# Three 3x3 convolutions composed into one 7x7 kernel, with the sums of tap products shared out anew

## The chip, the cores and the metric

One core of one Trainium2 chip runs the program. The metric is device microseconds of one launch; three runs of the kernel before gave 525.26, 525.75 and 525.93, median 525.75. The engines are called as the profile calls them: PE is TensorE (PEld its weight loads), DVE is VectorE, ACT is ScalarE, POOL is GpSimd, SP the engine whose queue issues the DMAs.

## The reference

The input is 8 images of 32 channels and 64 x 64 pixels, float32. Both layers normalize per channel (32 groups of one channel), add a branch, and keep the residual.

```
x = x + L0(gn(x))            # adaptive 3x3 aggregation
x = x + conv3x3(conv3x3(conv3x3(gn(x), w1), w2), w3)     # 32 -> 64 -> 64 -> 32 channels, zero padding, no bias

L0(x): gate = softmax over 4 of (gate_w x + gate_b);  v = value_w x
       theta, raw_base, raw_hyp = geom_w x + geom_b       # 4 each
       kern[r, s] = exp(-(pu/sig_u)^2 - (ps/sig_s)^2)     # 9 taps s, rotated by theta, widths from softplus
       w = gate * kern, normalized over r and s
       agg[r, c] = sum over the 9 taps of w[r, s] * v[c] shifted by s;  out = pw_w agg + pw_b
```

No nonlinearity stands between the three convolutions, so away from the image's edge they are one linear map with a 7x7 kernel. At the edge they are not: each of the three pads its own input with zeros.

## The kernel before

Partitions hold 4 quarters of an image's rows times 32 channels; free dimension: 16 rows of 64 pixels. Images run through a software pipeline, and the order on each engine is written out by hand as a list of calls; semaphores tie the engines together. Each engine takes its list strictly in order.

**First layer, image i.** VectorE takes the statistics of `xraw` (`gn1_stats`), TensorE sums them over the quarters (`gn1_sums`), VectorE and GpSimd (`gn1_rstd`, a power) make scale and shift, ScalarE writes the normalized image twice: `xc` (`norm1`) and `xn` with a border (`norm1_padded`), whose halo rows SP copies. GpSimd adds opposite neighbours of `xn` (`pair_sum`, L2014, 4 per image), which makes 5 taps of 9, since opposite taps share a weight. TensorE multiplies `xc` by the geometry weights (`geometry`, L456), and VectorE and ScalarE turn that into tap weights (`tap_weights`, 29 small VectorE steps L974 to L1061 and 12 of ScalarE). TensorE transposes the taps to pixel-major (`values`, L474; 10 units per image: 2 halves of 5 taps, two PSUM banks), VectorE multiplies each unit by its weight (`mult`, L1093, 2048 elements, into `prod`). A half's five products are then summed: 4 additions, each given by the table `SUMS` to G (GpSimd, L1998), V (VectorE, L1103) or T (TensorE, which adds while it transposes back, `transpose_sums`, L489). ScalarE copies the sums out, TensorE applies the pointwise weights (L504), VectorE adds bias and input (`residual`, L1122).

**Second layer, image i.** Statistics as before (`gn2_*`), then `y`, split into a high and a low part (ScalarE `split_high`, VectorE `split_low`, L1136), copied by SP into `xq`, where four neighbouring rows stand on four groups of partitions. The first two convolutions run as three products of high and low parts each, in 32-bit "r" format (L415); their outputs are copied out again as high (ScalarE) and low parts. The third runs in full float32 on two 64-column halves of the array (L423). `result` (VectorE, L1144) adds the residual, which SP has copied into `x2r`.

The work of the second layer on image i-1 or i-2 fills TensorE's queue between the value transposes of image i. A value transpose waits for the product two units before it; a product waits for its value transpose and for the buffer it overwrites.

Of the kernel before, what the change touches and what calls it, by code (L numbers as in the profile page):

```python
# [5 lines left out]
F32 = mybir.dt.float32  # L6
F32R = mybir.dt.float32r
# [4 lines left out]
P = 128  # L12
IMAGES, C, H, W = 8, 32, 64, 64
G = 4
# [6 lines left out]
PW = W + 2  # L21
GEO = G * 4 * R
# [22 lines left out]
SUMS = [("GTTT", "GTTT"), ("GGVT", "GVVT")] + [("GGVV", "GVVT")] * (IMAGES - 2)  # L45
# [4 lines left out]
CHUNKS = ([(1, 8 * n, 8) for n in range(4)]  # L50
          + [(2, 0, 7), (2, 7, 7), (2, 14, 7), (2, 21, 6), (2, 27, 6)]
          + [(3, 0, 8), (3, 8, 8)])
N_CHUNK = len(CHUNKS)
TERMS = {1: 3, 2: 6, 3: 6}


TILES = (((0, 1), (1, 1)), ((0, 0), (1, 2)))
CONV_TERMS = [(n, term) for n, (layer, _, _) in enumerate(CHUNKS) for term in range(TERMS[layer])]
N_SPLIT, N_MID = 4, 9

LOW_V = [()] * (IMAGES - 1) + [tuple(range(N_SPLIT))]
# [5 lines left out]
def conv_l0_l1_kernel(nc, x, geo_w, geo_bias, val_w, pw_t, pw_b, w1, w2, w3, ident, sel_quarter,  # L67
                      masks, consts, out):
    ctx = ExitStack()
    with ctx:  # L70
# [20 lines left out]
        neg_i = sb("neg_i", [P, P], F32R)  # L91
        NC = (3 + 6) * P
        wc_hi = sb("wc_hi", [P, NC], F32R)
        wc_lo = sb("wc_lo", [P, NC], F32R)
        w3_sb = sb("w3_sb", [P, 9 * P])
# [17 lines left out]
        w_stage = prod[:, 4, 0:NC]  # L113
        agg = sb("agg", [P, G, BANK])

        x2 = sb("x2", [P, 4, 4, W])
        x2r = sb("x2r", [P, H // 4, W])
        st2 = sb("st2", [P, 2, 6])
        mv2 = sb("mv2", [P, 2])
        gn2 = sb("gn2", [P, 8])  # L120

        y = sb("y", [P, 2, 2, K8, PW])
        y_hi, y_lo = y[:, 0].bitcast(F32R), y[:, 1]

        xq = sb("xq", [P, 2, H // 2 + 2, PW], F32R)
        xq_hi, xq_lo = xq[:, 0], xq[:, 1]
        c1_hi = sb("c1_hi", [P, H // 2 + 2, PW], F32R)
        c1_lo = sb("c1_lo", [P, H // 2 + 2, PW], F32R)
        c2 = sb("c2", [P, H // 2 + 1, PW])

# [9 lines left out]
        w3_in = sem("w3_in")  # L140
        w_high = sem("w_high")
        w_low = sem("w_low")
        neg_ready = sem("neg_ready")
# [23 lines left out]
        x2r_in = sem("x2r_in")  # L167
        gn2_v = sem("gn2_v")
        gn2_pe = sem("gn2_pe")
        gn2_pow = sem("gn2_pow")  # L170
        y_done = sem("y_done")
        y_hi_done = sem("y_hi_done")
        y_lo_done = sem("y_lo_done")
        xq_in = [sem(f"xq_in_{g}") for g in range(G)]
        conv_done = sem("conv_done")
        hi_done = sem("hi_done")
        neg_done = sem("neg_done")
        lo_v = sem("lo_v")
        lo_a = sem("lo_a")
        out_done = sem("out_done")  # L180
        out_st = sem("out_st")

        N_FRONT_CONSTS, N_BACK_CONSTS = 4, 4
        N_PADS_V, N_PADS_P = 8, 6 * 2 + 2 + 2 * 2
# [27 lines left out]
        def lows(who, j, n):  # L212

            mine = [[(c in LOW_V[i]) == (who == "V") for c in range(N_SPLIT)] for i in range(j + 1)]
            return sum(sum(m) for m in mine[:j]) + sum(mine[j][:n])

        def wait_lows(eng, j, n):
            for who, s in (("V", lo_v), ("A", lo_a)):
                if lows(who, j, n):
                    eng.wait_ge(s, lows(who, j, n))  # L220

        def conv_bank(j, n):
            return conv_ps[(N_CHUNK * j + n) % N_CONV]

        def conv_cols(n):
            return CHUNKS[n][2] * W

        def split_parts(j, n):

            layer, j0, m = CHUNKS[n]  # L230
            ps = conv_bank(j, n)[:, 0:conv_cols(n)].rearrange("p (j w) -> p j w", w=W)
            if layer == 1:
                rows = slice(1 + j0, 1 + j0 + m)
                return [(ps, c1_hi[:, rows, 1:1 + W], c1_lo[:, rows, 1:1 + W])]
            half = [(0, P, 0, m)]
            if j0 == 0:
                half = [(MID, P, 0, 1), (0, P, 1, m)]
            if j0 + m == H // 2 + 1:
                half = [(0, MID, m - 1, m), (0, P, 0, m - 1)]
            return [(ps[a:b, q:r], c2[a:b, j0 + q:j0 + r, 1:1 + W], None)  # L240
                    for a, b, q, r in half]
# [4 lines left out]
        def _(sp):  # L246
# [4 lines left out]
            def load_x(j):  # L251
# [5 lines left out]
                if j == 0:  # L257
                    for dst, src in ((sel1_sb, sel_quarter), (val_w_sb, val_w), (geo_w_sb, geo_w),
                                     (geo_bias_sb, geo_bias)):
                        sp.dma_start(dst[:, :], src).then_inc(front_consts_in, 16)  # L260
                    for dst, src in ((consts_sb, consts), (ident_sb, ident), (pw_t_sb, pw_t), (pw_b_sb, pw_b)):
                        sp.dma_start(dst[:, :], src).then_inc(back_consts_in, 16)
                    for dst0, src, n in ((0, w1, 3), (3, w2, 6)):
                        sp.dma_start(w_stage[:, dst0 * P:(dst0 + n) * P], src).then_inc(weights_in, 16)
                    sp.dma_start(w3_sb[:, :], w3).then_inc(w3_in, 16)
# [9 lines left out]
            def by_slots(i, g):  # L275
                if g == 0:
                    wait(y_lo_done, i + 1)
                    if i >= 1:
                        wait(conv_done, N_CHUNK * (i - 1) + 4)
                for s in range(4):  # L280
                    j0 = (2, 1, 1, 0)[s] + K8 * g
                    sp.dma_start(xq[C * s:C * s + C, :, j0:j0 + K8, :].bitcast(F32),  # L282
                                 y[C * g:C * g + C, :, (s + 1) % 2, :, :]).then_inc(xq_in[g], 16)

            def by_quads(i):
                wait(x2_done, 2 * i + 2)
                if i >= 1:
                    wait(out_st, 64 * i)
                for g in range(G):
                    for s in range(4):  # L290
                        sp.dma_start(x2r[C * s:C * s + C, 4 * g:4 * g + 4, :],
                                     x2[C * g:C * g + C, s, :, :]).then_inc(x2r_in, 16)

            def store(j):
                wait(out_done, 2 * j + 2)
                for s in range(4):
                    dst = out[j, :, :, :].rearrange("c (q s) w -> c q s w", s=4)[:, :, s, :]
                    sp.dma_start(dst, x2r[C * s:C * s + C, :, :]).then_inc(out_st, 16)

            load_x(0)  # L300
            halo(0)
            load_x(1)
            halo(1)
            load_x(2)
            by_quads(0)
# [6 lines left out]
            halo(3)  # L312
# [3 lines left out]
            by_slots(1, 3)  # L316
            store(0)
            by_quads(1)
            load_x(4)
            by_slots(2, 0)  # L320
            by_slots(2, 1)
            halo(4)
            by_slots(2, 2)
            store(1)
            by_slots(2, 3)
            by_quads(2)
            load_x(5)
            halo(5)
# [3 lines left out]
            by_slots(3, 3)  # L332
            store(2)
            by_quads(3)
            load_x(6)
            halo(6)
            by_slots(4, 0)
            by_slots(4, 1)
            by_slots(4, 2)
            store(3)  # L340
            by_slots(4, 3)
            by_quads(4)
# [3 lines left out]
            by_slots(5, 2)  # L346
            halo(7)
            by_slots(5, 3)
            store(4)
            by_quads(5)  # L350
# [5 lines left out]
            by_quads(6)  # L356
# [5 lines left out]
            by_quads(7)  # L362
            store(7)
            wait(out_st, 16 * 4 * IMAGES)

        def conv_operands(n, term):
            layer, j0, m = CHUNKS[n]
            t, dx = term // 3, term % 3
            cols = slice(dx, dx + W)
            if layer == 1:  # L370
                rows, hi, lo, first = slice(1 + j0, 1 + j0 + m), xq_hi, xq_lo, 0
            else:
                rows, hi, lo, first = slice(j0 + t, j0 + t + m), c1_hi, c1_lo, 3
            return first + term, hi[:, rows, cols], lo[:, rows, cols]

        def lo_needed(n):
            layer, j0, m = CHUNKS[n]
            return min(4, (j0 + m - 1) // 8 + 1)

        @block.tensor  # L380
        def _(pe):
            def conv_term(j, k):
                n, term = CONV_TERMS[k]
                bank = conv_bank(j, n)
                if term == 0:

                    before = N_CHUNK * j + n - N_CONV
                    if before >= 0:
                        pj, pn = divmod(before, N_CHUNK)
                        if pn < N_SPLIT:  # L390
                            wait_lows(pe, pj, pn + 1)
                        elif pn < N_MID:
                            pe.wait_ge(hi_done, N_MID * pj + pn + 1)
                        else:
                            pe.wait_ge(out_done, 2 * pj + pn - N_MID + 1)
                    if n < 4:
                        for g in range(G):
                            if g <= n + 1 and (g == n + 1 or n == 0):
                                pe.wait_ge(xq_in[g], 64 * (j + 1))
                    elif n < N_MID:  # L400
                        wait_lows(pe, j, lo_needed(n))
                    else:
                        pe.wait_ge(hi_done, N_MID * j + (7 if n == N_MID else 9))
                        if j == 0 and n == N_MID:
                            pe.wait_ge(w3_in, 16)
# [1751 lines left out]
```

## Time and profile before

| | us |
|---|---|
| median of 3 runs | 525.75 |
| profiled execution, first to last instruction | 521.9 |
| PE busy | 461.2 (88%) |
| DVE busy | 396.1 (76%) |
| ACT busy | 189.2 (36%) |
| POOL busy | 187.5 (36%) |

The busy times are means over stages that differ: PE is idle for much of the first 100 us and full after that. In the chain of work that ended last PE has 70%, DVE 11%, issue 8%, POOL 4%, ACT 3%. A matmul on float32 data stands as two records in the trace.

### The profile page before, as it was taken

To read this page: it belongs to the slowest core of one execution; us is meant where nothing else is said; L and a number is where in the kernel's file an instruction comes from. 1 tells how busy PE (TensorE), PEld (TensorE's weight loads), DVE (VectorE), ACT (ScalarE), POOL (GpSimd) and SP (SyncE) were. 2 spreads that over 40 slices of the span, in tenths; PEclk is the share of its full clock that TensorE was granted. 3 is DMA by queue.
4 is the path that set the end of the run, shared out by engine and by line. 5 is a ranking of instruction groups with operands and counts; after the bars stand their busy time and mean duration, and the time that the engine had idled before them with its cause. 6 is when DMAs were issued, how large, how long until landed. Compare 5 with 4: busy or idle time off the path is not lost.

```text
span 521.9 us, 6931 instructions
## 1 busy us (share of the span) xinstructions
PE 461.2 (88%) x2543; PEld 338.6 (65%) x2543; DVE 396.1 (76%) x536; ACT 189.2 (36%) x337; POOL 187.5 (36%) x93
## 2 busy tenths in 40 slices
PE   1347594799999999999998999899999999999995
PEld 1247383757854887488756885689558846884871
DVE  2598988999999999888898999899898994121101
ACT  3522420474145415461427234731554132430210
POOL 2152807712692163218370447054641720000000
PEclk9999785799999999999999999999999999999999
DMA  5100002520008210541072102711271017108201
GB/s 156 41 2 4 0 1 80 117 55 22 20 6 195 52 40 2 130 112 52 5 173 67 48 5 52 167 28 41 52 160 42 1 37 171 40 1 187 58 3 41
DMA packets 38225, 32.22 MB, mean 62 GB/s; under 512 B 24112, under 2 KB 28720, under 8 KB 38192
## 3 DMA queue, kind: packets, MB, share of 16 engines
q1 hardware_dynamic: 38192, 31.77, 25.7%
q8 instruction: 21, 0.34, 0.3%
q14 instruction: 12, 0.10, 0.1%
HBM read 5.66 MB, written 4.19 MB: 19 GB/s over the span
## 4 chain that ended last, share of the span: by engine, by line
PE 70%; DVE 11%; issue 8%; POOL 4%; ACT 3%; SPq 2%; DMA 2%; DVEq 0%; POOLq 0%; ACTq 0%
PE conv_ps L415 35%; PE conv_ps L423 14%; PE agg_ps L489 9%; PE val_ps L474 5%; DVE prod L1093 5%; PE geo_ps L456 3%; PE pw_ps L504 2%; POOL prod L1998 2%; SPq L282 2%; PE conv_ps L437 1%; POOL xs L2014 1%; DMA xq<-y 1%; DVE prod L1103 1%; DVE y L1136 1%; DMA xraw<-in_x 1%
## 5 line engine op out<-in xcount | busy, mean ns | idle before, releaser
L1093 DVE TENSOR_TENSOR prod<-val_ps,tapw 128x2048 f32<-128x2048 f32 x80 | 180.5, 2283 | 5.9 <-PE val_ps L474 4.8
L1998 POOL TENSOR_TENSOR prod<-prod 128x2048 f32<-128x2048 f32 x23 | 105.3, 4579 | 128.8 <-DVE prod L1093 128.8
L415 PE MATMUL conv_ps<-c_hi,wc_hi 128*128 128x448 f32 (+1 forms) x240 | 91.8, 382 | 0.7 <-ACT c_lo L1726 0.7
L423 PE MATMUL conv_ps<-c,w_sb 128*64 128x512 f32 x384 | 89.7, 602 | 0.0
L2014 POOL TENSOR_TENSOR xs<-xn 128x1024 f32<-128x1024 f32 x32 | 71.0, 2226 | 52.1 <-DMA xn<-xn 21.3
L415 PE MATMUL conv_ps<-c_hi,wc_lo 128*128 128x448 f32 (+1 forms) x240 | 86.3, 359 | 0.0
L415 PE MATMUL conv_ps<-c_lo,wc_hi 128*128 128x448 f32 (+1 forms) x240 | 86.2, 359 | 0.0
L489 PEld LDWEIGHTS agg_ps<-ident_sb,prod 128*128 128x128 f32 x480 | 59.0, 151 | 23.0 <-issue 13.2
L489 PE MATMUL agg_ps<-ident_sb,prod 128*128 128x128 f32 x480 | 67.2, 290 | 6.0 <-DVE prod L1103 4.4
L415 PE MATMUL conv_ps<-xq,wc_hi 128*128 128x512 f32 x192 | 64.0, 414 | 5.1 <-DMA xq<-y 3.0
L1103 DVE TENSOR_TENSOR prod<-prod 128x2048 f32<-128x2048 f32 x27 | 61.6, 2286 | 0.4
L1718 ACT ACTIVATE c<-conv_ps 64x64 f32<-64x64 f32 (+3 forms) x56 | 22.6, 417 | 101.9 <-PE conv_ps L415 101.8
L474 PE MATMUL val_ps<-ident_sb,xs 128*128 128x128 f32 x256 | 43.3, 297 | 13.8 <-DVE prod L1093 13.4
L423 PEld LDWEIGHTS conv_ps<-c,w_sb 128*64 128x64 f32 x384 | 24.7, 135 | 43.5 <-issue 43.4
L1697 ACT ACTIVATE agg<-agg_ps 128x512 f32<-128x512 f32 x64 | 37.2, 593 | 40.3 <-PE agg_ps L489 39.6
L415 PEld LDWEIGHTS conv_ps<-c_hi,wc_hi 128*128 128x128 f32 x240 | 45.4, 189 | 8.6 <-issue 5.0
L474 PEld LDWEIGHTS val_ps<-ident_sb,xs 128*128 128x128 f32 x256 | 33.6, 155 | 23.9 <-DVE prod L1093 17.4
L415 PEld LDWEIGHTS conv_ps<-xq,wc_hi 128*128 128x128 f32 x192 | 33.8, 189 | 22.0 <-issue 9.6
L415 PEld LDWEIGHTS conv_ps<-c_hi,wc_lo 128*128 128x128 f32 x240 | 45.2, 188 | 3.0
L415 PEld LDWEIGHTS conv_ps<-c_lo,wc_hi 128*128 128x128 f32 x240 | 45.4, 189 | 2.6
L1144 DVE TENSOR_TENSOR x2r<-conv_ps,x2r 128x512 f32<-128x512 f32 x16 | 11.0, 687 | 36.7 <-PE conv_ps L423 36.7
L415 PE MATMUL conv_ps<-xq,wc_lo 128*128 128x512 f32 x96 | 38.4, 400 | 0.0
(109 smaller groups left out, 456.7 us busy)
## 6 DMA issues: line engine op xcount, KB each, us to landing
xq<-y SPq DMA_DIRECT2D x128, 132.0 KB, 2.6
xraw<-in_x SPq DMA_DIRECT2D x32, 128.0 KB, 2.7
x2r<-x SPq DMA_DIRECT2D x128, 32.0 KB, 1.8
out_y<-x2r SPq DMA_DIRECT2D x32, 128.0 KB, 2.8
w_sb<-in_w SPq DMA_DIRECT2D x1, 576.0 KB, 5.0
xn<-xn SPq DMA_DIRECT2D x16, 24.8 KB, 1.8
prod<-in_w SPq DMA_DIRECT2D x1, 384.0 KB, 4.0
prod<-in_w SPq DMA_DIRECT2D x1, 192.0 KB, 2.5
```

What stands on the lines that cost most here:

```text
L415: mm = nc.tensor.matmul(bank[:, 0:conv_cols(n)], weights, lo if part == 1 else hi, start=term == part == 0, stop=final and part == 2)
L423: mm = nc.tensor.matmul(bank[MID * rows:MID * rows + MID, :], w3_sb[:, at:at + MID], src, start=term == 0, stop=final)
L456: mm = nc.tensor.matmul(geo_ps[:, k * GEO:(k + 1) * GEO], xc[:, i % 2, k * P:(k + 1) * P], geo_w_sb[:, :], start=k == 0, stop=k == K8 - 1, ...
L474: mm = nc.tensor.matmul(val_ps[u % 2][:, kk * P:(kk + 1) * P], src, ident_sb[:, :], is_transpose=True, start=kk == 0, stop=kk == KK - 1, s ...
L489: mm = nc.tensor.matmul(agg_ps[n % N_AGG][:, kk * P:(kk + 1) * P], product(i, TAPS * h + b)[:, at0:at0 + P], ident_sb[:, :], is_transpose= ...
L1093: v.tensor_tensor(dst, val.unsqueeze(2).to_broadcast([P, B, R, C]), wgt.unsqueeze(3).to_broadcast([P, B, R, C]), ALU.mult).then_inc(mult_d ...
L1103: v.tensor_tensor(product(i, TAPS * h + a), product(i, TAPS * h + a), product(i, TAPS * h + b), ALU.add).then_inc(add_v, 1)
L1144: v.tensor_tensor(x2r[:, 8 * n:8 * n + 8, :], ps, x2r[:, 8 * n:8 * n + 8, :], ALU.add).then_inc(out_done, 1)
L1697: s.activation(agg[:, n % G, :], agg_ps[n % N_AGG][:, :], ACT.Copy).then_inc(agg_sb, 1)
L1718: op = s.activation(hi, src, ACT.Copy)
L1998: p.tensor_tensor(product(i, TAPS * h + a), product(i, TAPS * h + a), product(i, TAPS * h + b), ALU.add).then_inc(add_g, 1)
L2014: p.tensor_tensor(xs[:, n], xn[:, a[0], a[1]], xn[:, b[0], b[1]], ALU.add).then_inc(pairs_done, 1)
```

## The change

1. The weights of the three convolutions are loaded raw and composed on the chip: TensorE turns w2 and w1 (`turn`), multiplies w3 by w2 (`first_weights`, 55 matmuls) and that by w1 (`second_weights`, 161 matmuls, on two halves of the array's rows); ScalarE copies each step out (`take_turn`, `take_first`, `take_second`). This stands in the queues among the first layer's work on images 0 and 1.
2. The second layer is then 60 steps per image (`conv_term`): two banks, each one half of the columns; per bank 14 main steps (7 columns of the kernel, two groups of four input rows), 7 row corrections for the image's top and bottom line, 6 column corrections and 3 corner corrections. Each step is two float32 matmuls, one for each 64 columns of the array.
3. The residual is put into the centre tap: the kernel's middle column is increased by the standard deviation times the identity (`centre_weights`, VectorE, one small step per image), and the result adds the mean (`result`, now ScalarE). The splitting into high and low parts, the copies between the convolutions and the copies of `x2` by SP (`by_quads`) are gone; `xq` has two buffers.
4. `SUMS` gives GpSimd 6 of an image's 8 additions where it gave 3, VectorE 1 where it gave 4, TensorE 1 as before (from image 2 on).
5. The order of the calls on every engine is written anew.

```diff
-SUMS = [("GTTT", "GTTT"), ("GGVT", "GVVT")] + [("GGVV", "GVVT")] * (IMAGES - 2)
+SUMS = [('GTTT', 'GTTT'), ('GGGT', 'GGVT'), ('GGGT', 'GGVG'), ('GGGT', 'GGVG'), ('GGGT', 'GGVG'), ('GGGT', 'GGVG'), ('GGGT', 'GGVG'), ('GGGT', 'GGVG')]
+CONV = ([("main", t, dx) for dx in DX_ORDER for t in range(2)] + [("rows", 0, dx) for dx in range(MAIN)]
+        + [("cols", t, n) for n in range(3) for t in range(2)] + [("corner", 0, n) for n in range(3)])
...
+            def first_weights(n):
+                if n == 0:
+                    pe.wait_ge(turned, 2)
...
+                    mm = nc.tensor.matmul(conv_ps[n % N_CONV][:, to:to + m * C], w2_sb[:, 2 * b2 + a2 if a2 < 2 else 6 + b2, :],
+                                          w3_sb[:, b:b + m, 2 - a, :], start=k == 0,
+                                          stop=k == len(terms) - 1, skip_group_check=True)
...
+            def second_weights(n, part):
...
+                if n >= 1 and part == 0:
+                    pe.wait_ge(kb_done, all_taken(n))
...
+                        mm = nc.tensor.matmul(conv_ps[half][:, to * C:(to + m) * C], w[rows, 4 * b + half + a, :],
+                                              v_sb[rows, e, at * C:(at + m) * C], start=part == seg == 0, stop=last,
+                                              skip_group_check=True)
...
             def conv_term(j, k):
...
+                for half in range(2):
+                    part = slice(2 * C * half, 2 * C * half + 2 * C)
...
+                    if kind == "main":
+                        cols = slice(m + b * W // 2, m + b * W // 2 + W // 2)
+                        w = wmid[:, j % 2, t, :] if m == MAIN // 2 else kb[:, t, LEFT + m, :]
+                        mm = nc.tensor.matmul(bank[part, :], w, src[:, every, cols], start=n == 0, stop=False)
...
+            def centre_weights(i):
+                dve.wait_ge(gn2_pow, i + 1)
...
+                v.scalar_tensor_tensor(wmid[:, i % 2, :, :], centre_sb[:, :, :], gn2[:, i, 4:5],
+                                       kb[:, :, LEFT + MAIN // 2, :], ALU.mult, ALU.add).then_inc(wmid_done, 1)
...
+            def result(j, b):
+                act.wait_ge(conv_done, 2 * j + b + 1)
...
+                s.activation(outb[:, j % 2, :, b * W // 2:(b + 1) * W // 2],
+                             conv_ps[b][:, :].rearrange("p (q w) -> p q w", w=W // 2), ACT.Identity,
+                             bias=gn2[:, j, 0:1]).then_inc(out_done, 1)
```

The order on TensorE at the program's start, in the kernel before: the sums of the first group norm (`geo_ps<-mv`, `geo_ps<-gn`), the geometry and the first value transposes.

```order
L515 MATMUL geo_ps<-mv,sel_sb 128x1
L519 MATMUL geo_ps<-gn,sel_sb 128x1
L456 MATMUL geo_ps<-geo_w_sb,xc 128x64 x8
L474 MATMUL val_ps<-ident_sb,xc 128x128 x4
L515 MATMUL geo_ps<-mv,sel_sb 128x1
```

The same place now (`w_in` are the raw weights, L375 is `first_weights`, in groups of five matmuls; one more group follows the last row, then the second sum of the group norm, then five groups, and then the geometry).

```order
L355 MATMUL conv_ps<-ident_sb,w_in 64x128 x3
L358 MATMUL conv_ps<-ident_sb,w_in 64x64 x3
L362 MATMUL agg_ps<-ident_sb,w_in 128x128 x3
L454 MATMUL pw_ps<-ident_sb,val_w_sb 128x128
L525 MATMUL geo_ps<-mv,sel_sb 128x1
L375 MATMUL conv_ps<-w_sb 128x96
L375 MATMUL conv_ps<-w_sb 128x32
L375 MATMUL conv_ps<-w_sb 128x96 x2
L375 MATMUL conv_ps<-w_sb 128x32
```

The turning of the weights, which waits for their loads, now stands ahead of the first group norm's sum, and the composition's first step between that sum and the next.

The order on VectorE from the first product of image 4, in the kernel before (`prod<-val_ps,tapw` are the products, L1122 the residual and L1128 the statistics of image 3).

```order
L1093 TENSOR_TENSOR prod<-val_ps,tapw 128x2048
L1122 SCALAR_TENSOR_TENSOR x<-pw_ps,pw_b_sb,xraw 128x4x64 x2
L1093 TENSOR_TENSOR prod<-val_ps,tapw 128x2048
L1122 SCALAR_TENSOR_TENSOR x<-pw_ps,pw_b_sb,xraw 128x4x64 x2
L1093 TENSOR_TENSOR prod<-val_ps,tapw 128x2048
L1128 BN_STATS st<-x 128x6
```

The same now, from the third product of image 4 (`geo`, `ch` and `small` are the tap weights of image 5: L954 to L966 do what L977 to L989 did).

```order
L951 TENSOR_TENSOR geo<-geo_ps,geo_bias_sb 128x512
L1063 TENSOR_TENSOR prod<-val_ps,tapw 128x2048
L954 TENSOR_SCALAR ch<-geo 128x128
L956 TENSOR_REDUCE small<-geo 128x32
L959 TENSOR_SCALAR ch<-ch 128x128
L962 TENSOR_TENSOR ch<-geo,small 128x128
L966 SCALAR_TENSOR_TENSOR ch<-ch,geo 128x128
L1063 TENSOR_TENSOR prod<-val_ps,tapw 128x2048
L969 SCALAR_TENSOR_TENSOR ch<-ch 128x128
```

The tap weights of the odd image have moved between the products of the even one; they stood behind the ninth product before.

The order on GpSimd for images 4 and 5, in the kernel before, from the second addition of image 4 (`prod<-prod` are additions of products, `xs<-xn` pair sums).

```order
L1998 TENSOR_TENSOR prod<-prod 128x2048
L1988 TENSOR_TENSOR gn<-gn 128x1
L1984 TENSOR_TENSOR gn<-gn 128x1
L2014 TENSOR_TENSOR xs<-xn 128x1024 x2
L1998 TENSOR_TENSOR prod<-prod 128x2048
L2014 TENSOR_TENSOR xs<-xn 128x1024 x2
L1998 TENSOR_TENSOR prod<-prod 128x2048 x2
```

And now, from the first addition of image 4.

```order
L1864 TENSOR_TENSOR prod<-prod 128x2048 x3
L1880 TENSOR_TENSOR xs<-xn 128x1024
L1864 TENSOR_TENSOR prod<-prod 128x2048
L1880 TENSOR_TENSOR xs<-xn 128x1024
L1864 TENSOR_TENSOR prod<-prod 128x2048
L1880 TENSOR_TENSOR xs<-xn 128x1024 x2
L1864 TENSOR_TENSOR prod<-prod 128x2048 x5
```

Ten additions stand within this stretch, where there were four, or five with the one ahead of the rows shown; the last of each image's waits for VectorE's one addition.

## Rows read from the trace of the kernel before

**Rows 1.** Table of stretches (us; busy, instructions; granted clock, DMA share, GB/s)

```profile
core 0 of [0], span 521.9 us
core 0: us, PE busy (x) PEld busy (x) DVE busy (x) ACT busy (x) POOL busy (x), PEclk, DMA share, GB/s
0.00:32.00 32.00, 7.98 (x33) 6.98 (x33) 16.06 (x54) 12.11 (x19) 6.22 (x26) 1.00 0.27 80
32.00:129.00 97.00, 71.67 (x416) 58.62 (x417) 87.50 (x111) 35.74 (x63) 44.74 (x18) 0.86 0.15 35
129.00:341.00 212.00, 206.60 (x1173) 148.80 (x1172) 192.69 (x258) 90.86 (x162) 94.35 (x36) 1.00 0.30 71
```

**Rows 2.** VectorE in order of time (start, us, instruction): four tap products

```profile
31.87 2.29 DVE L1093 TENSOR_TENSOR prod<-val_ps,tapw 128x2048 f32<-128x2048 f32 x1
...
128.89 2.28 DVE L1093 TENSOR_TENSOR prod<-val_ps,tapw 128x2048 f32<-128x2048 f32 x1
...
340.76 4.49 DVE L1093 TENSOR_TENSOR prod<-val_ps,tapw 128x2048 f32<-128x2048 f32 x2
...
431.68 2.29 DVE L1093 TENSOR_TENSOR prod<-val_ps,tapw 128x2048 f32<-128x2048 f32 x1
```

**Rows 3.** Groups by line (busy us, mean ns; idle before, releasers)

```profile
L1093 DVE TENSOR_TENSOR prod<-val_ps,tapw 128x2048 f32<-128x2048 f32 x80 | 180.5, 2283 | 5.9 <-PE val_ps L474 4.8 <-POOL prod L1998 0.3
L1998 POOL TENSOR_TENSOR prod<-prod 128x2048 f32<-128x2048 f32 x23 | 105.3, 4579 | 128.8 <-DVE prod L1093 128.8
...
L2014 POOL TENSOR_TENSOR xs<-xn 128x1024 f32<-128x1024 f32 x32 | 71.0, 2226 | 52.1 <-DMA xn<-xn 21.3 <-PE val_ps L474 20.5 <-ACT xn L1635 10.2
...
L1103 DVE TENSOR_TENSOR prod<-prod 128x2048 f32<-128x2048 f32 x27 | 61.6, 2286 | 0.4
...
L1122 DVE SCALAR_TENSOR_TENSOR x<-pw_ps,pw_b_sb,xraw 128x256 f32<-128x256 f32 x32 | 13.9, 477 | 20.4 <-DMA x2r<-x 17.7 <-PE pw_ps L504 2.7
...
L1144 DVE TENSOR_TENSOR x2r<-conv_ps,x2r 128x512 f32<-128x512 f32 x16 | 11.0, 687 | 36.7 <-PE conv_ps L423 36.7
...
L1136 DVE TENSOR_TENSOR y<-y 128x1024 fp32r<-128x1024 f32 x8 | 10.6, 1330 | 3.6 <-ACT y L1713 3.6
```

**Rows 4.** VectorE and GpSimd in order of time, at three places

```profile
20.63 0.28 DVE L1013 TENSOR_TENSOR ch<-ch,geo 128x128 f32<-128x128 f32 x1
...
53.78 4.38 POOL L2014 TENSOR_TENSOR xs<-xn 128x1024 f32<-128x1024 f32 x2 [5.30 <-PE val_ps L474]
54.15 2.15 DVE L1011 TENSOR_TENSOR ch<-ch,geo 128x128 f32<-128x128 f32 x1 [0.39 <-ACT geo L1667]
56.22 2.08 DVE L1013 TENSOR_TENSOR ch<-ch,geo 128x128 f32<-128x128 f32 x1
...
149.83 4.56 POOL L1998 TENSOR_TENSOR prod<-prod 128x2048 f32<-128x2048 f32 x1
151.56 2.29 DVE L1093 TENSOR_TENSOR prod<-val_ps,tapw 128x2048 f32<-128x2048 f32 x1 [0.35 <-PE val_ps L474]
153.76 1.70 DVE L1136 TENSOR_TENSOR y<-y 128x1024 fp32r<-128x1024 f32 x1
```

**Rows 5.** Chain that ended last (start, us): the last image's convolution

```profile
478.84 26.56 PE conv_ps L415 x126
505.40 10.56 PE conv_ps L423 x48
```

**Rows 6.** TensorE in order of time: sixteen geometry records; two 64-column weight loads

```profile
316.02 1.90 PE L456 MATMUL geo_ps<-geo_w_sb,xc 128*128 128x64 f32 x16
...
470.01 0.14 PEld L423 LDWEIGHTS conv_ps<-c,w_sb 128*64 128x64 f32 x2 [0.29 <-issue]
```

**Rows 7.** Head: weight loads' issue and landing (KB, us), TensorE's first work

```profile
6.35 0.91 SPq L264 DMA_DIRECT2D prod<-in_w  x2
6.62 0.56 PE L515 MATMUL geo_ps<-mv,sel_sb 128*128 128x1 f32 x2 [6.62 <-DVE mv L908]
11.94 3.68 PE L456 MATMUL geo_ps<-geo_w_sb,xc 128*128 128x64 f32 x16 [3.61 <-ACT xc L1628]
...
prod<-in_w SPq DMA_DIRECT2D x1, 384.0 KB, 4.0
```

More of the change, by code:

```diff
@@ L139, in conv_l0_l1_kernel @@
         weights_in = sem("weights_in")
[L140 to L143, printed above, removed]
+        first_pe = sem("first_pe")
+        v_out = sem("v_out")
+        turn_pe = sem("turn_pe")
+        turned = sem("turned")
+        centre_done = sem("centre_done")
+        rows_pe = [sem(f"rows_pe_{n}") for n in range(2)]
+        kb_done = sem("kb_done")
         pads_v = sem("pads_v")
@@ L210, in left, with taken, placed, all_taken @@
             return [0] + [b for (a, b), who in zip(ADDS, SUMS[i][h]) if who == "T"]
[L212 to L241, printed above, removed]
+        def taken(n):
+            return sum(len(placed(i)) for i in ROWS2[n])
+        def placed(i):
+            if LEFT <= i < LEFT + MAIN:
+                return [(kb[C * s:C * s + C, t, :, C * r:C * r + C], s) for t in range(2) for r in range(2)
+                        for s in range(4) if 4 * t + s - r == i - LEFT]
+            side = 0 if i < LEFT else 1
+            r, s = EDGE[i][0], 1 + EDGE[i][1]
+            return [(kt[C * s:C * s + C, side, :, C * r:C * r + C], s)]
+        def all_taken(n):
+            return sum(taken(m) for m in range(n))
         block = ctx.enter_context(nc.Block())
@@ L601, in _ @@
             transpose_sums(1, 7)
-            convs(0, 16, 18)
+            pointwise(1, 1)
+            gn2_sums(1, 0)
+            gn2_sums(1, 1)
+            convs(0, 0, 5)
+            gn1_sums(3, 0)
+            convs(0, 5, 7)
+            gn1_sums(3, 1)
+            convs(0, 7, 11)
+            geometry(3)
+            convs(0, 11, 13)
             values(2, 2)
-            pointwise(1, 1)
-            convs(0, 18, 21)
+            convs(0, 13, 15)
             values(2, 3)
-            convs(0, 21, 28)
+            convs(0, 15, 28)
@@ L699, in _ @@
-            convs(2, 10, 14)
-            take_high(2, 3)
+            pointwise(3, 1)
+            gn2_sums(3, 0)
+            gn2_sums(3, 1)
+            convs(2, 0, 6)
+            gn1_sums(5, 0)
+            convs(2, 6, 9)
+            gn1_sums(5, 1)
+            convs(2, 9, 13)
             values(4, 2)
-            convs(2, 14, 19)
+            convs(2, 13, 15)
+            geometry(5)
             values(4, 3)
-            convs(2, 19, 22)
-            pointwise(3, 1)
-            convs(2, 22, 26)
+            convs(2, 15, 22)
@@ L1370, in _ @@
             tap_weights(4, 5)
+            residual(3, 0)
             tap_weights(4, 6)
+            gn2_stats(3, 0)
             tap_weights(4, 7)
```

1417 lines of the change are left out of this document (633 added, 784 removed).

## The prediction

> **What bounds the kernel now.** I read the table of stretches first [rows 1], then VectorE's order of time for the marks between them [rows 2], the groups by line for the price of each operation [rows 3], and the order of time of VectorE and GpSimd side by side [rows 4]. The reader is to see four stretches. Up to the first tap product at 31.87 it is a chain of small steps. From 32 to 129 VectorE is busy 87.50 of 97 us and TensorE waits. From 129 to 341, images 2 to 5, both are full: TensorE 206.60 of 212, VectorE 192.69. After the last product at 431.68 TensorE works off the convolutions of two images. So the loop has two near-equal owners, 106 us for a pair of images, and what is taken from TensorE pays only as far as VectorE gets shorter too.
>
> The rows that decide are [rows 4]. Two GpSimd pair sums run from 53.78 to 58.16. The two VectorE steps issued there, L1011 and L1013, take 2.15 and 2.08 us; the same L1013 took 0.28 for image 0, at 20.63. Each ends as one GpSimd instruction ends. At 153.76 L1136 sits until the GpSimd add begun at 149.83 is over (154.39), and so lasts 1.70, against 1.33 on average [rows 3]. A tap product, which reads PSUM, runs through the same add at its usual 2.29 (151.56). So an operation of VectorE with its data in SBUF and a GpSimd operation exclude each other, and VectorE's queue stands meanwhile. In this kernel it costs little: GpSimd's 23 adds fall under products, residuals and statistics.
>
> **The change, part by part.**
>
> TensorE, convolutions. Removed per image: 126 + 48 matmul records, 26.56 + 10.56 = 37.1 us where they stand alone [rows 5]. Added: 56 matmuls of 64 columns by 512, two records each, as L423: 112 x 10.56/48 = 24.6 us. Beside them 64 small ones (32, 16 and 1 columns), 128 records. No row has one. Bounds: 0.07 each, the pitch of a 64-column weight load (two in 0.14), and 0.12, the geometry's record with twice the weight columns (1.90/16) [rows 6]; below, nothing, if they hide in their neighbour's columns. I take 0.07, since they load 64 columns: 9.0 us. Sum 33.6 against 37.1: 3.5 us per image less, bounds 24.6 to 40.
>
> VectorE. Per image before: 192.69/4 = 48.2 us. Three of four adds go to GpSimd (3 x 2.29 = 6.9 [rows 3]); the low split (1.3) and two results (2 x 0.69) leave, the residual is two operations instead of four of 0.48 (about 0.5 less); one small operation for the centre tap comes (0.3). That leaves 38.4, 77 per pair.
>
> GpSimd. Six adds per image instead of three: 6 x 4.58 = 27.5, with four pair sums of 2.2 some 37 us per image, 75 per pair, each in VectorE's way. And VectorE's order changes: the tap weights of the odd image now stand between the products of the even one (order above), just where the even image's adds run. I walked one pair through both queues with the durations of [rows 3]; a GpSimd instruction that follows the one before directly lets one VectorE operation in between, as at 56. Even image: the add of units 2 and 3 starts under L959, which waits 4.5; the next add follows at once, L962 waits 4.6; then 2.4 behind the first add of the second half (L985), 4.5 behind the next (L990), 4.3 behind the last (L1014). The first add hides under products. Odd image: three adds hide under products; 4.4 on the second group norm's small step (L892), 2.2 on the centre tap (L1105), 4.5 on L959 of the next image's taps, and three pair sums one after the other, 6.4 together. Sum 38 us per pair. What is queued behind each: the products, for which TensorE's value transposes and the transposes of sums wait in turn.
>
> A pair is then 77 busy + 9.7 idle as before ((212 - 192.69)/2) + 38 + 2.5 (the odd image's group norm sums stand behind six conv steps, about 5 us, of which VectorE has work for half) = 127 against 106. TensorE needs two times 33.6 and what it does besides, 103.3 - 74.2 = 29: 96, so it waits for VectorE. Bounds: 96 if nothing of the 38 shows, and 77 + 10 + 75 = 162 if VectorE stands through all of GpSimd's work.
>
> How long one wait can be is not settled by [rows 4]: the longest is 2.15, behind sums of 2.1 us; behind an add of 4.6 only its last 0.6 shows. The Trainium skill ("SBUF — State Buffer", section "SBUF: two separate sides") says that the two engines' shared port pair is locked for the whole instruction, for VectorE operations in a two-port mode or with two SBUF inputs. The rows agree in kind. By that rule the wait is up to 4.6 and the pair 127; if a wait were capped near the 2.15 seen, a dozen waits would make 25 instead of 38, and the pair 114.
>
> Head, to the first product. TensorE's queue now begins with nine weight transposes that wait for the three weight loads. Before, loads issued from 6.35 took 4.0 for 384 KB: 10.4; nine records at 3.68/16 = 0.23 [rows 7] end at 13, and the group norm sum follows there instead of at 6.62. Between its two sums stand 10 composition matmuls (20 records x 0.23 = 4.6), before the geometry another 25 (50 records, 0.12 to 0.23: 6 to 11.5, taken as 7). The geometry ends near 28 instead of 15.6. Then the tap chain, 16.3 long before (15.6 to 31.87 [rows 2]), meets the pair sums of its own image (two waits, 4) and on ScalarE, ahead of its last exponential, the second image's two normalizations and four copies of composed weights (some 3 more). First product at 51: +19. Bounds +6 (the weight loads alone) and +30.
>
> From there to the product of image 2: 97 before. VectorE loses two adds and the split (-5.9). Image 0's two adds and the pair sums against the taps of image 1: +12. Image 1's waits, as in the odd image above and less those of [rows 4]: +9. The second composition (161 matmuls, 322 records x 0.11 = 35 us) fits into TensorE's idle time here, 97 - 71.67 = 25, plus the 12 us that the stretch grows; if it ran at 0.23 it would be 74 and set the pace. 112: +15, bounds -6 and +40.
>
> Last pair to its last product: the walk puts it 88 after the first, 91 before: -3. Tail, 90 before: one VectorE add 2.3, one GpSimd add 4.6, transposes, copies, the pointwise product and the group norm about 10; the normalization and 16 row copies hide under the second half of image 6's convolution (17.5); then 33.6 for image 7, 0.6 and 2.8 for the store: 73, -17.
>
> Transfers: the 16 re-layout copies of x2 per image go; their queue waits mostly for others, so nothing. The residual in the centre tap costs the small VectorE operation counted.
>
> Sum on the profiled execution: 521.9 + 19 + 15 + 2 x 21 - 3 - 17 = 578. The median shown is 525.75, 3.9 above that span; with it 582.
>
> **The rivals.**
>
> TensorE sets the pace (other side: faster). One mechanism: the GpSimd instructions find VectorE waiting for value transposes anyway, so the 38 us lie in time that VectorE would lose to TensorE. It decides where the waits per pair fall under 10. For it: TensorE is at 97% in the loop now. Against: it falls to 96 of 127. Pairs of 98, head +19, second stretch +3, last pair -11, tail -17: 521.9 + 22 - 16 - 28 = 500, with 3.9 some 504. 15%.
>
> Capped waits: pairs of 114, second stretch +8: 582 - 26 - 7 = 549. Against it, both waits in [rows 4] last to the end of the other's instruction. 20%.
>
> The composition runs at the head's 0.23 per record: the second stretch is set by TensorE, 74 + 71.67 = 146 against 112, partly beside: +25, 607. For it: the granted clock was 0.86 on average from 32 to 129 [rows 1], between its levels of 1.2 and 2.4 GHz, where TensorE paused; against it, TensorE pauses less now. 12%.
>
> **How the numbers follow.** The sum as it stands 53%: 582, its own range 565 to 600. Slower by over 0.2% in three of the four cases and nearly all of the space between: 83%; faster 14%, from the first rival; within 0.2% (about what a measurement of this kernel tells from no change) 3%. The range 530 to 625 leaves out the fast rival and the far end of cold composition with long waits.
>
> **What would show it.** First tap product near 51; products of image 2 and 6 near 163 and 418; VectorE's L959, L962, L985, L990 with means above 1.5 us though their shortest is about 0.3; GpSimd busy over half the span; TensorE near 80% in the loop instead of 97%; convolution of the last image alone about 34 us. It is wrong if those VectorE operations keep their 0.3 us under GpSimd's adds, or if TensorE stays full from image 2 on.

## The result and the profile after

The changed kernel takes 595.87 us (median of 4 runs, 594.78 to 597.1) where the kernel before takes 525.5 (median of 4; the first three gave 525.75): ratio 1.1349, 95% interval 1.132 to 1.1377. The forecast was 582, range 530 to 625. Its profiled execution spans 595.2 us.

The table of stretches of the changed kernel comes first; the cuts are the first products of images 0, 2, 4 and 6 and the last product of all. The columns are those of [rows 1].

```profile
0.00:58.00 58.00, 44.57 (x238) 42.84 (x240) 18.22 (x58) 20.91 (x33) 10.01 (x19) 0.94 0.15 37
58.00:171.20 113.20, 91.31 (x637) 70.91 (x634) 97.20 (x117) 38.31 (x66) 53.20 (x19) 0.75 0.12 30
171.20:304.30 133.10, 104.53 (x736) 52.54 (x736) 115.68 (x118) 30.65 (x53) 75.82 (x24) 0.87 0.13 33
304.30:430.00 125.70, 107.38 (x742) 53.09 (x740) 108.21 (x109) 31.58 (x53) 72.97 (x23) 0.88 0.12 30
430.00:525.00 95.00, 84.52 (x614) 43.88 (x610) 83.92 (x71) 20.70 (x33) 59.69 (x18) 0.87 0.13 31
525.00:595.20 70.20, 64.20 (x532) 28.28 (x532) 8.47 (x13) 7.03 (x11) 6.04 (x3) 0.96 0.17 40
```

The reader is to see two things. TensorE, full in images 2 to 5 before [rows 1], is busy 212 of 259 us there (82%), at a mean granted clock of 0.87 to 0.88. And VectorE, which has fewer adds than before, is busier: 431.7 us in all against 396.1. Its rows say with what. VectorE from 313 us on, image 4's products with image 5's tap weights between them, and image 5's last ones:

```profile
start us, us, engine line op out<-in xcount [idle before <-releaser]
314.13 4.44 DVE L959 TENSOR_SCALAR ch<-ch 128x128 f32<-128x128 f32 x1
318.49 0.28 DVE L962 TENSOR_TENSOR ch<-geo,small 128x128 f32<-128x128 f32 x1
318.69 4.61 DVE L966 SCALAR_TENSOR_TENSOR ch<-ch,geo 128x128 f32<-128x128 f32 x1
323.23 2.28 DVE L1063 TENSOR_TENSOR prod<-val_ps,tapw 128x2048 f32<-128x2048 f32 x1
354.08 0.28 DVE L1011 TENSOR_REDUCE small<-ch 128x32 f32<-128x128 f32 x1
354.27 4.45 DVE L1014 TENSOR_TENSOR ch<-ch 128x128 f32<-128x128 f32 x1
```

GpSimd at the same times:

```profile
313.96 4.52 POOL L1864 TENSOR_TENSOR prod<-prod 128x2048 f32<-128x2048 f32 x1 [0.45 <-DVE prod L1063]
318.65 4.50 POOL L1864 TENSOR_TENSOR prod<-prod 128x2048 f32<-128x2048 f32 x1 [0.17 <-POOL prod L1864]
353.99 4.58 POOL L1864 TENSOR_TENSOR prod<-prod 128x2048 f32<-128x2048 f32 x1 [6.54 <-DVE prod L1073]
```

A step of 0.2 to 0.3 us lasts as long as the add beside it, and ends with it: L959 at 318.57, the add at 318.48. One step (L962) passes between two adds that follow each other. The products behind them in the queue stand meanwhile, and TensorE's value transposes wait for those products, 32.7 us over the run where it was 15.7 before (us in total, times, longest):

```profile
PE val_ps L481 <- DVE prod L1063: 32.7, 10, 6.8
```

Over the run the same lines have these durations (min/median/max in ns):

```profile
L959 DVE TENSOR_SCALAR ch<-ch x8: 209/1024/4562, 35.1 to 461.0; 128x128 f32<-128x128 f32 x8
L985 DVE SCALAR_TENSOR_TENSOR ch<-geo,ch x8: 409/424/2553, 42.0 to 473.8; 128x256 f32<-128x256 f32 x8
L990 DVE TENSOR_TENSOR ch<-ch,geo x8: 278/284/4636, 44.3 to 476.6; 128x128 f32<-128x128 f32 x8
L892 DVE SCALAR_TENSOR_TENSOR gn<-gn,mv x16: 219/220/4506, 14.9 to 544.0; 128x1 f32<-128x1 f32 x16
L1011 DVE TENSOR_REDUCE small<-ch x8: 275/278/280, 54.7 to 490.5; 128x32 f32<-128x128 f32 x8
```

### The profile page after: what moved, and what is told of

It is laid out like the page before. It is cut to its first block and busy times, and to the rows that moved or that the text cites. A ratio compares the mean times of both kernels' runs of the same rounds, so it can differ in the third digit from the quotient of the medians.

```text
span 595.2 us, 8487 instructions
## 1 busy us (share of the span) xinstructions
PE 496.5 (83%) x3484; PEld 291.5 (49%) x3484; DVE 431.7 (73%) x483; ACT 149.2 (25%) x247; POOL 277.7 (47%) x104
## 5 line engine op out<-in xcount | busy, mean ns | idle before, releaser
L1864 POOL TENSOR_TENSOR prod<-prod 128x2048 f32<-128x2048 f32 x43 | 195.4, 4549 | 122.3 <-DVE prod L1063 96.3
L428 PE MATMUL conv_ps<-xq,kb 128*64 128x512 f32 x768 | 201.9, 661 | 0.0
L428 PEld LDWEIGHTS conv_ps<-xq,kb 128*64 128x64 f32 x768 | 54.7, 146 | 92.9 <-issue 92.6
L498 PE MATMUL agg_ps<-ident_sb,prod 128*128 128x128 f32 x480 | 75.2, 317 | 21.1 <-ACT agg L1640 16.8
L481 PE MATMUL val_ps<-ident_sb,xs 128*128 128x128 f32 x256 | 48.4, 320 | 27.4 <-DVE prod L1063 25.9
L428 PE MATMUL conv_ps<-xq,wmid 128*64 128x512 f32 x128 | 33.2, 613 | 0.0
L398 PE MATMUL conv_ps<-v_sb,w_sb 64*128 64x160 f32 (+2 forms) x154 | 25.3, 385 | 0.7 <-ACT kb L1634 0.7
L375 PE MATMUL conv_ps<-w_sb 64*128 64x96 f32 (+1 forms) x110 | 24.3, 410 | 0.0
L375 PEld LDWEIGHTS conv_ps<-w_sb 64*128 64x128 f32 x110 | 23.7, 328 | 0.2
L398 PE MATMUL conv_ps<-v_sb,w1n_sb 64*128 64x32 f32 (+2 forms) x168 | 23.0, 338 | 0.4 <-ACT kt L1634 0.4
L892 DVE SCALAR_TENSOR_TENSOR gn<-gn,mv 128x1 f32<-128x1 f32 x16 | 22.2, 1387 | 0.6
L398 PEld LDWEIGHTS conv_ps<-v_sb,w1n_sb 64*128 64x128 f32 x168 | 21.1, 261 | 1.0 <-ACT kt L1634 0.7
```

The lines of the kernel that those rows point to most:

```text
L375: mm = nc.tensor.matmul(conv_ps[n % N_CONV][:, to:to + m * C], w2_sb[:, 2 * b2 + a2 if a2 < 2 else 6 + b2, :], w3_sb[:, b:b + m, 2 - a, :] ...
L398: mm = nc.tensor.matmul(conv_ps[half][:, to * C:(to + m) * C], w[rows, 4 * b + half + a, :], v_sb[rows, e, at * C:(at + m) * C], start=par ...
L428: mm = nc.tensor.matmul(bank[part, :], w, src[:, every, cols], start=n == 0, stop=False)
L481: mm = nc.tensor.matmul(val_ps[u % 2][:, kk * P:(kk + 1) * P], src, ident_sb[:, :], is_transpose=True, start=kk == 0, stop=kk == KK - 1, s ...
L498: mm = nc.tensor.matmul(agg_ps[n % N_AGG][:, kk * P:(kk + 1) * P], product(i, TAPS * h + b)[:, at0:at0 + P], ident_sb[:, :], is_transpose= ...
L892: v.scalar_tensor_tensor(t[:, 2:3], t[:, 1:2], t[:, 1:2], mv[:, 1:2], ALU.mult, ALU.add).then_inc(sem_v, 1)
```

## The experiments

The theory to be tested: the 70 us are VectorE standing still for GpSimd's adds. Its rivals: the new order of the lists as such, TensorE's low clock, the composition in the head, or simply the number of adds on GpSimd.

**1. Narrow adds.** In GpSimd's `add_products`:

```diff
-                p.tensor_tensor(product(i, TAPS * h + a), product(i, TAPS * h + a), product(i, TAPS * h + b),
-                                ALU.add).then_inc(add_g, 1)
+                p.tensor_tensor(product(i, TAPS * h + a)[:, 0:64], product(i, TAPS * h + a)[:, 0:64],
+                                product(i, TAPS * h + b)[:, 0:64], ALU.add).then_inc(add_g, 1)
```

> The changed kernel with each of GpSimd's 43 product adds cut to 64 of its 2048 columns (the other columns are not added, so the sums are incomplete); all five instruction lists stay. Theory (a GpSimd add and a VectorE step with SBUF operands exclude each other for the whole add): the steps on the small tap-weight tiles fall back to 0.2 to 0.4 us, the 35 and 31 us per pair of images by which they are longer than their shortest go except for the pair sums' part, TensorE (496 us busy) becomes the bound, and the time falls to 500 to 535. Rival 1 (the new order of the lists, or TensorE's waits and low clock, make the pair long): the steps get short, but the pair stays above 120 us and the time above 575. Rival 2 (waits have a fixed price per meeting, whatever the add's length): the steps stay at 1.5 us and more, the time above 575.

Measured: 503.92 us, ratio to before 0.9616 (0.957 to 0.9663), 92 us below the changed kernel with the same five lists. The page's line of busy times, and from the table of stretches images 2 to 5:

```profile
PE 459.1 (92%) x3484; PEld 271.5 (54%) x3484; DVE 345.4 (69%) x483; ACT 149.3 (30%) x247; POOL 95.7 (19%) x104
```

```profile
154.40:263.20 108.80, 99.17 (x736) 49.73 (x736) 89.46 (x118) 30.56 (x53) 25.21 (x24) 0.91 0.17 41
263.20:358.40 95.20, 95.20 (x742) 48.01 (x740) 79.97 (x109) 31.72 (x53) 21.97 (x23) 1.00 0.16 38
```

VectorE executes the same 483 instructions in 345.4 instead of 431.7 us: 86.3 us were waits behind adds. TensorE's busy time falls too, 496.5 to 459.1, and without the pauses its granted clock is back at 1.00 in the second of the two stretches. Both rivals, which had the time above 575, fall. Run 1 alone does not show that the waits are all of it, since narrow adds also bring the sums to TensorE earlier; run 6, with full adds, answers that.

**2. Half adds.** The same edit with 1024 columns.

> The changed kernel with each of GpSimd's 43 product adds cut to 1024 of its 2048 columns (half of the sums are left out), lists as they are. Theory (whole-instruction exclusion): adds of about 2.3 us, longest VectorE wait about 2.3 instead of 4.6, and about half of what the narrow adds give back: 545 to 570. Rival (a meeting has a fixed price, or a wait is capped near 2.15): time within 10 us of the changed kernel.

Measured: 533.09 us, ratio 1.0153 (1.013 to 1.0176). GpSimd's add and a VectorE line (min/median/max):

```profile
L1864 POOL TENSOR_TENSOR prod<-prod x43: 2342/2367/2499, 63.6 to 468.2; 128x1024 f32<-128x1024 f32 x43
...
L990 DVE TENSOR_TENSOR ch<-ch,geo x8: 284/286/2468, 44.5 to 415.9; 128x128 f32<-128x128 f32 x8
```

The longest wait has halved with the add: 2.47 behind adds of 2.37, 4.64 behind adds of 4.55. Gone are 63 of the 92 us, more than half (12 us below the expected span's lower end). VectorE's waits fell in the same measure: its busy time is down by 55.9 us where the narrow adds took off 86.3, since fewer steps meet an add as well: 37 last over 0.3 us longer than the shortest of their line, against 47 in the changed kernel.

```profile
PE 467.0 (88%) x3484; PEld 276.2 (52%) x3484; DVE 375.8 (71%) x483; ACT 149.5 (28%) x247; POOL 184.2 (35%) x104
```

**3. The same instructions in another order.** The five lists alone are written anew; helpers, sums and instructions stay.

> The changed kernel with the same sums (the same 43 adds on GpSimd, 7 on VectorE) and the same instructions, but all five engines' lists in another order: an engine takes the next step whose inputs are there, VectorE prefers products, residuals and statistics while GpSimd adds, and the composition's matmuls stand behind everything else of image 0. Theory (what costs is where VectorE's SBUF steps stand against the adds, not how many adds GpSimd has): pairs of 110 to 120, first product below 45, time 510 to 545. Rival (GpSimd's share of the adds is what costs, in whatever order): pairs of 125 and more, time above 570.

Measured: 546.43 us, ratio 1.0405 (1.0377 to 1.0434), 49 us below the changed kernel and just outside the expected span. Pairs take 117.1 and 116.5, as the theory had it, and the first product stands at 47.4 instead of below 45; the rival, above 570, is out. What kept it above the kernel before shows in part in TensorE's waits (us in total, times, longest):

```profile
PE conv_ps L428 <- DMA xq<-y: 18.4, 2, 10.3
```

The longer of the two waits is image 7's: image 6's convolution was over before image 7's 16 row copies had been issued. What issuing them costs stands in the next run's row: 11.37 us for 16 copies (10.63 in this run; 10.05 in the changed kernel, 0.63 each).

**4. The composition with the old sums**, first order:

> The composed convolution alone: the adds shared out as in the kernel before (GGVV/GVVT for images 2 to 7: 23 on GpSimd, 27 on VectorE), lists ordered by the same rule as in the run with the other order. Theory (the composition saves TensorE about 9 us per image in the convolutions and costs it about 75 once, so it is worth little by itself; the loss came with the sums): 500 to 530. Rival (the composition is the loss: head plus second stretch, 48 us): 555 to 575.

Measured: 541.34 us, ratio 1.0303 (1.0261 to 1.0345): between the two expectations. TensorE's wait, and from SP's order of time the copies of image 7:

```profile
PE conv_ps L428 <- DMA xq<-y: 18.7, 2, 10.2
```

```profile
486.77 11.37 SPq L279 DMA_DIRECT2D xq<-y  x16
```

Inconclusive by itself: 19 us of it are again the copies at the end, so a third order, with them beside a convolution, was needed.

**5. The changed sums without the composition.** `SUMS` of the changed kernel in the kernel before, GpSimd's `add_products` with the changed kernel's waits, GpSimd's list extended by the added calls, with some of its other calls moved to fit:

```diff
-SUMS = [("GTTT", "GTTT"), ("GGVT", "GVVT")] + [("GGVV", "GVVT")] * (IMAGES - 2)
+SUMS = [('GTTT','GTTT'),('GGGT','GGVT')]+[('GGGT','GGVG')]*6
```

> The kernel before, with its old convolutions and its orders of the other four engines, but with the changed kernel's sums (43 adds on GpSimd, 7 on VectorE); GpSimd's list takes each add as soon as its products are there. Theory (what costs is where VectorE's steps stand against the adds; in the old order products, residuals and statistics stand there): close to the kernel before, 510 to 545, longest tap-weight steps far fewer than one per add. Rival (the share of the adds on GpSimd costs by itself, some 30 us per pair): 580 to 630.

Measured: 598.61 us, ratio 1.1423 (1.139 to 1.1455). The theory's expectation was wrong and the rival's span came in: in the old order too the added adds meet VectorE's steps. That more adds on GpSimd cost this in whatever order is what runs 3 and 6 rule out. Busy times:

```profile
PE 485.0 (81%) x2543; PEld 353.3 (59%) x2543; DVE 420.7 (70%) x516; ACT 188.9 (32%) x337; POOL 276.4 (46%) x113
```

VectorE has 20 adds of 2.28 us fewer than in the kernel before, 45.7 us, and is busy 24.6 us longer: 70 us of waits, which is what the run loses (74). So the sums alone bring the whole loss, in an order that was not made for them.

**6. A third order.** Again only the lists. For image 4, in VectorE's list:

```diff
-            mult(4, 3)
-            tap_weights(5, 1)
-            tap_weights(5, 2)
-            tap_weights(5, 3)
-            tap_weights(5, 4)
-            tap_weights(5, 5)
-            mult(4, 4)
+            mult(4, 3)
+            mult(4, 4)
+            mult(4, 5)
+            mult(4, 6)
+            mult(4, 7)
+            mult(4, 8)
+            residual(3, 1)
+            gn2_stats(3, 1)
+            gn2_spread(3)
+            mult(4, 9)
```

> The changed kernel's instructions and sums again, in a third order: as in the run with the other order, but the lists are chosen with a DMA issue counted at the 0.63 us that it took there, and so that image 7's copies come under image 6's convolution. Theory (the order alone decides): below the kernel before, 495 to 525, with 43 adds on GpSimd and TensorE at 88% and more. Rival (the exclusion of 43 long adds cannot be ordered away, as the 74 us of longer VectorE steps in the run with the other order suggest): 540 and more.

Measured: 505.51 us, ratio 0.9658 (0.9624 to 0.9692). This is the changed kernel, instruction for instruction, 90 us faster. Busy times, then VectorE and GpSimd at image 4's products:

```profile
PE 457.4 (91%) x3484; PEld 277.1 (55%) x3484; DVE 368.7 (73%) x483; ACT 150.5 (30%) x247; POOL 274.8 (55%) x104
```

```profile
240.38 8.88 DVE L1042 TENSOR_TENSOR prod<-val_ps,tapw 128x2048 f32<-128x2048 f32 x4
249.77 11.08 DVE L1042 TENSOR_TENSOR prod<-val_ps,tapw 128x2048 f32<-128x2048 f32 x5 [0.52 <-POOL prod L1843]
```

```profile
240.63 13.72 POOL L1843 TENSOR_TENSOR prod<-prod 128x2048 f32<-128x2048 f32 x3 [4.90 <-DVE prod L1052]
254.52 13.71 POOL L1843 TENSOR_TENSOR prod<-prod 128x2048 f32<-128x2048 f32 x3 [0.17 <-POOL prod L1843]
```

Six adds, 27.4 us of GpSimd, lie beside these nine products, a residual, statistics and the tenth product, none of which waits; the tap weights come after them. GpSimd is as busy as in the changed kernel (274.8 against 277.7), VectorE 63 us less. Not all waits are gone: 33 steps of VectorE still last over 0.3 us longer than the shortest of their line, 49.5 us in all, against 47 steps and 117.4 us in the changed kernel. TensorE is busy 204 of the 209.5 us of images 2 to 5 all the same, so most of what is left stands where TensorE does not wait for it.

**7. Only the interleaved tap weights moved.** For images 2, 4 and 6, `tap_weights(i + 1, ...)` between the products go behind `mult(i, 9)`; nothing else.

> The changed kernel with one edit in VectorE's list: for images 2, 4 and 6 the tap weights of the next image that stand between the ten products are put behind the tenth; the other four lists stay. Theory (a wait is not removed by moving one block while TensorE's list and GpSimd's list keep their places: the taps then meet the later adds and pair sums): 580 to 592, fewer long waits in the even images, TensorE's waits for values shorter. Rival (the interleaved tap weights are the whole cost, as the prediction's walk put it): 21 + 20 + 20 us of waits go, below 560.

Measured: 590.91 us, ratio 1.1277 (1.1246 to 1.1308): 5 us less than the changed kernel. VectorE's busy time falls by 22.9 us, and TensorE's wait for sums grows from 16.8 to 47.3 (the changed kernel's row first):

```profile
PE agg_ps L498 <- ACT agg L1640: 16.8, 5, 8.9
PE agg_ps L498 <- ACT agg L1640: 47.3, 6, 12.9
```

VectorE gets shorter and the end hardly moves: TensorE's and GpSimd's lists were made for the other order, and TensorE now waits for sums instead. Moving this one block in one list does not help.

**8. The old sums in the third order's manner.**

> The composed convolution with the old shares (23 adds on GpSimd, 27 on VectorE), lists found by the same rule as the third order. Theory (once the adds lie beside products, it makes no difference who adds, since TensorE sets the pace): within 10 us of the 505.5 of the changed kernel in the third order. Rival (fewer adds on GpSimd are still better): 490 or less; other rival (VectorE with 20 more adds of 2.3 us becomes the bound): 520 and more.

Measured: 531.59 us, ratio 1.0132 (1.0096 to 1.0168). The theory's 505.5 is missed by 26 us and the second rival's span came in, but not by its mechanism: VectorE is busy 387.7 us, 19 more than in run 6, yet in images 2 and 3 it is TensorE that is full (first row below). TensorE waits 19.0 us for products over the run (second row) and 8.6 for the row copies. The stretch of images 0 and 1 alone takes 22 us more than in run 6 (115.7 against 93.6). As the lists differ too, this run does not say what the shares are worth.

```profile
155.10:268.20 113.10, 112.08 (x860) 54.65 (x858) 96.28 (x125) 33.30 (x55) 58.58 (x18) 0.98 0.16 38
PE val_ps L481 <- DVE prod L1066: 19.0, 9, 7.1
```

**9. Sums shared out freely.** `SUMS` chosen per image (24 adds on GpSimd, 20 on VectorE, 20 in TensorE's transposes, against 43, 7 and 14), lists as in run 6.

> The composed convolution with sums shared out image by image (fewer adds on GpSimd, more in TensorE's transposes, letters chosen freely), lists in the same manner as the third order. It should be the fastest if TensorE is the bound and the exclusion only a matter of order: 485 to 515. If the exclusion or the copies at the end still decide: 530 and more.

Measured: 494.71 us, ratio 0.9475 (0.9422 to 0.9528): faster than both kernels, and than run 6 by 11 us. Busy times, and the stretch of images 2 and 3:

```profile
PE 463.9 (94%) x3580; PEld 285.0 (58%) x3580; DVE 359.1 (73%) x496; ACT 151.4 (31%) x247; POOL 193.1 (39%) x85
```

```profile
150.80:255.40 104.60, 104.08 (x810) 54.23 (x810) 90.27 (x122) 33.69 (x55) 48.09 (x18) 1.00 0.18 45
```

There TensorE is full and at its full clock: it is the bound, and a pair costs 104 instead of the changed kernel's 129. Run 6's pairs cost 105 too; the 11 us come from the last pair and the end, 25 us shorter than run 6's, less 16 that images 0 and 1 take longer. Sums and lists both differ from run 6, so which of them brings it is open.

**10. The kernel before in an order found by the same rule.**

> The kernel before with nothing but its five lists in an order found by the same rule as the third order of the changed kernel; sums and convolutions are the old ones. If the new orders gain something that has nothing to do with the composition, this gains too: 500 to 515. If the composition is what gains (9 us of TensorE per image in the convolutions less 75 once, so nearly nothing), it stays within 10 us of the kernel before or gets slower.

Measured: 530.12 us, ratio 1.0122 (1.0098 to 1.0147). The way of ordering gains nothing by itself on the old kernel; so, as far as one such order shows, what runs 6 and 9 gain comes with the composition and the new sums together (with the old sums, runs 4 and 8, the composition takes 541 and 532). Whether a still better order of the old kernel exists is open.

## Why the prediction was right, and where not

*The mechanism.* Right: runs 1, 2 and 6 show it, by narrower adds, half adds and an order that keeps the two apart. The waits are whole instructions, so the rival with waits capped at 2.15 is out (4.64 behind an add of 4.55). The Trainium skill ("SBUF — State Buffer", section "SBUF: two separate sides") has the lock for VectorE operations in a two-port mode or with two SBUF inputs; the trace agrees, also in what it leaves free: the reductions, with one SBUF input, keep their 0.28 us beside an add (354.08 above). One SBUF input does not free every step: L959 has one, and waits 4.44 (314.13 above); whether it runs in a two-port mode no row shows.

*VectorE's walk.* 38 us of waits per pair were forecast. Counting the VectorE instructions that last over 0.3 us longer than the shortest of their line, 37.8 us in 15 steps stand between the first products of images 2 and 4, 32.8 in 12 between those of 4 and 6 (the 35 and 31 in run 1's expectation are a little low). The places were right in part: with image 4, L959, L985, L990 and L1014 as said, the wait after the first on L966 instead of L962; with image 2, mostly others. So the test by means above 1.5 us fails for L962 (0.74), L985 (1.11) and L990 (1.05): a line waits in some images and not in others. Pairs take 133.1 and 125.7, forecast 127: VectorE's work is 77 us per pair as forecast, its waits 35 instead of 38, its idle time 17.5 instead of 12. GpSimd, forecast busy over half the span, is busy 47% of it.

*Share or order.* The prediction put the price on six adds per image and on the moved tap weights together. Run 5 shows that the added adds are enough; run 6 that they are not the cost as such; run 7 that moving the tap weights back, the other lists left as they are, gives 5 us.

*A mark was misread.* The product at 128.89 in [rows 2] is the third of image 2; its first starts at 123.10. The stretch before is therefore 91 instead of 97, and images 2 to 5 take 108.8 per pair instead of 106. Against the third product after, at 176.24, the forecast of 163 was 13 short: 7 in the head, 6 behind it. From there to image 6's first product it is 253.7, forecast 254.

*Head:* 58.0, forecast 51. The first composition's records were mis-sized. TensorE's rows of the head:

```profile
12.06 0.85 PE L355 MATMUL conv_ps<-ident_sb,w_in 128*64 128x128 f32 x3 [12.06 <-DMA w_in<-in_w]
...
14.63 4.47 PE L375 MATMUL conv_ps<-w_sb 64*128 64x96 f32 x20
19.04 0.58 PE L529 MATMUL geo_ps<-gn,sel_sb 128*128 128x1 f32 x2
19.55 10.87 PE L375 MATMUL conv_ps<-w_sb 64*128 64x96 f32 x50
30.35 3.67 PE L463 MATMUL geo_ps<-geo_w_sb,xc 128*128 128x64 f32 x16
```

The 50 records ahead of the geometry take 0.22 each, 10.9 us, where 7 was taken; the 20 ahead of them agree (4.5 against 4.6). That is 4 of the 7 us; the turning ends at 14.2 instead of 13, and the two group norm sums, 0.4 and 0.6, had no term. The tap chain from the geometry's end (34.0) is 24.0 long, forecast 23.

*Behind the head:* the second composition's records (L398; TensorE's busy time comes first) hold TensorE for 7.59 + 26.54 = 34.1 us, 0.11 each, as taken:

```profile
0.00:58.00 58.00, 7.59 (x68) 7.43 (x70) 0.94 0.15 37
58.00:171.20 113.20, 26.54 (x257) 24.43 (x254) 0.75 0.12 30
```

So the third rival, 0.23 per record and 25 us, is out, although the granted clock of this stretch is 0.75. From 58.0 to the product at 176.24 VectorE is busy 102.2 us, where the terms of the forecast make 102.6 (87.5 - 5.9 + 12 + 9). The 6 us are VectorE's idle time, 16.0 instead of 9.5, which the forecast left as it was; 10.5 of it ends with a result of TensorE, and no run takes this apart.

*Last pair and tail:* 95.0 and 70.2, forecast 88 and 73 (the tail's terms as written add up to 71.4). What makes the last pair 7 longer is open; 24 us of VectorE's waits stand in it, and the forecast does not give the walk's number for it. The last image's convolution alone is shorter than forecast. Its second half on TensorE:

```profile
575.03 10.72 PE L428 MATMUL conv_ps<-xq,kb 128*64 128x512 f32 x48
585.54 1.97 PE L428 MATMUL conv_ps<-xq,wmid 128*64 128x512 f32 x8
587.30 0.99 PE L431 MATMUL conv_ps<-xq,kt 128*64 128x32 f32 x28
588.09 0.90 PE L438 MATMUL conv_ps<-xq,kb 128*64 128x16 f32 x24
588.79 0.53 PE L442 MATMUL conv_ps<-xq,kt 128*64 128x1 f32 x12
```

From 575.03 to the end of its last record 14.3 us, some 28.5 for an image: the main part 12.3 per half as forecast, the 64 small records 2.0 (0.03 each) where 0.07 was taken. So the convolutions save 8.6 us per image, 69 in all, and the composition's 24.3 + 34.1 us of records take most of that back (the 75 in the expectations of runs 4 and 10 is too high). TensorE's busy time without the waits (run 1) is 459.1, before 461.2; what takes up the other 8 us or so is not shown.

*The first rival* priced a kernel whose waits vanish at 504: run 1 takes 503.9, run 6 505.5. That it fits so well is partly luck: run 1's head is 7 us longer than that rival's, its last pair and tail together 10 shorter. With the lists as they stood its condition, waits under 10 us per pair, was missed by a factor of three.

## What to carry to other kernels

In this kernel an add on GpSimd left VectorE undisturbed only where VectorE had work beside it that does not wait: operations that read PSUM, reductions, statistics. Steps from SBUF to SBUF stood for what was left of the add, up to 4.6 us, with two inputs (L966) as with one (L959). Not every wait costs time: run 6 keeps 49.5 us of them and is as fast as run 1. Look first at what stands behind a wait. A new division of the work and a new order of the lists belong together: the same instructions took 596 or 505 us. And a convolution that becomes cheaper per image by 8.6 us, 69 in all, may have spent most of it already in its preparation, 58 here: count both on the same engine, and where records overlap count the time once.

## Not expected of the hardware

A VectorE step on 128x1 elements (L892, 0.22 us) waits as long as one on 128x128: up to 4.5 us. A lower granted clock of TensorE came with such waits: from 340 to 360 us, where TensorE was busy 15.16 of 20 us, the granted clock was 0.74, and it was 1.00 in the 20 us after it with 19.78 busy. With the same lists and no waits of that length (run 1) it is 1.00 for the whole pair of images 4 and 5.

```profile
340.00:360.00 20.00, 15.16 (x104) 7.83 (x104) 17.65 (x15) 7.96 (x14) 12.04 (x4) 0.74 0.12 27
360.00:380.00 20.00, 19.78 (x162) 9.39 (x160) 19.63 (x19) 2.86 (x5) 12.93 (x3) 1.00 0.09 28
```
